# Issue order of the last int8 products in a two-layer vision tower: half 0 moved behind the last projection

## The diff under test

The two products of half 0 leave pass 3 on TensorE. They are issued right behind its last projection, ahead of the matmuls on ones. ScalarE's two row scalings of them move to between the centring steps of half 1. GpSimd's four multiplications and four additions for half 0 move behind both of its square roots and its part of the quantisation of half 1. Both products of half 1 now come behind the transposes; VectorE alone scales all four tiles of half 1 and adds `h` to them. The stores are issued in the order pair 0, tiles 4 and 5, pair 2, tiles 6 and 7. The amount of arithmetic is the same.

```diff
@@ uses_of_a
         if p < PASSES - 1:
             order += [("x", p, i) for i in range(HT)]
-        else:
-            order += [("product", 0, s) for s in range(D_OUT)]
...
-    for s in range(D_OUT):
-        order += [("int8", 1, 2 * s), ("int8", 1, 2 * s + 1), ("product", 1, s)]
+    order += [("product", 0, s) for s in range(D_OUT)]
+    order += [("int8", 1, i) for i in range(HT)]
+    order += [("product", 1, s) for s in range(D_OUT)]
@@ sync
-            for i in range(0, HT, 2):
+            def store_pair(i):
                 sp.wait_ge(y_ready, i + 2)
                 sp.dma_start(out[:, i:i + 2, :], y[:, i:i + 2, :]).then_inc(y_out, 16)
-            for i in range(HT, TILES):
-                if i % 2 == 0:
-                    sp.wait_ge(y_ready, HT + (i - HT) // 2 + 1)
-                else:
-                    sp.wait_ge(y_last, (i - HT) // 2 + 1)
+
+            def store_tile(i):
+                sp.wait_ge(y_last, i - HT + 1)
                 sp.dma_start(out[:, i, :], y[:, i, :]).then_inc(y_out, 16)
+
+            store_pair(0)
+            store_tile(HT)
+            store_tile(HT + 1)
+            store_pair(2)
+            store_tile(HT + 2)
+            store_tile(HT + 3)
@@ gpsimd, attention
                 if p < PASSES - 1:
                     split_all(p)
-                else:
-                    pool.wait_ge(act_emptied, A["scale", KD - 1] + 1)
-                    finish(0)
                 split_o(4)
                 split_o(5)
                 if p < PASSES - 1:
                     split_o(6)
                     split_o(7)
-                else:
-                    finish(2)
@@ gpsimd, end
             deviation(7, 0)
             quantise_first()
             deviation(8, 2)
-            finish_fourth()
-            finish_sixth()
+            pool.wait_ge(act_emptied, A["scale", KD - 1] + 1)
+            finish(0)
+            finish(2)
@@ tensor, attention
                 else:
-                    int8_product(0, 0)
-                    int8_product(0, 1)
                     attend(p, 2)
@@ tensor, end
+            int8_product(0, 0)
+            int8_product(0, 1)
             stay_warm()
             pe.wait_ge(first_quantised, 1)
             int8_transpose(1, 0)
             int8_transpose(1, 1)
-            int8_product(1, 0)
             for i in range(2, HT):
                 pe.wait_ge(last_quantised, i - 1)
                 int8_transpose(1, i)
+            int8_product(1, 0)
             int8_product(1, 1)
@@ scalar, attention
                 else:
-                    empty_product(0, 0)
-                    empty_product(0, 1)
                     exp(p, 3)
@@ scalar, end
             centre(7, 1, 0, 2)
             keep_h(0)
+            empty_product(0, 0)
             centre(8, 1, 2, HT)
+            empty_product(0, 1)
             empty_int8(1, 0, 2)
             keep_h(1)
-            act.wait_ge(scales_ready, 1)
-            act.activation(y[:, HT, :], filled(("product", 1, 0))[:, 0:D], ACT.Identity,
-                           scale=tscale[:, HT:HT + 1]).then_inc(act_emptied, 1)
             empty_int8(1, 2, 3)
@@ vector
             def add_h(i):
-                settle()
+                dve.wait_ge(dve_step, done[0] - TILES + 1 + i)
                 dve.wait_ge(h_kept, i - HT + 1)
                 dve.tensor_tensor(y[:, i, :], y[:, i, :], h[:, i, :], ALU.add).then_inc(y_last, 1)
...
             turned_last()
-            dve.wait_ge(act_emptied, A["product", 1, 0] + 1)
+            dve.wait_ge(act_full, A["product", 1, 0] + 1)
+            dve.wait_ge(scales_ready, 2)
+            step(scaled(0, 0))
             step(scaled(0, 1))
-            add_h(HT + 1)
-            dve.wait_ge(scales_ready, 2)
             dve.wait_ge(act_full, A["product", 1, 1] + 1)
-            scaled(1, 0).then_inc(last_scaled, 1)
+            step(scaled(1, 0))
             step(scaled(1, 1))
-            add_h(HT + 3)
+            for i in range(HT, TILES):
+                add_h(i)
```

More of the change, by code:

```diff
@@ L289, in build @@
         last_columns = sem("last_columns")
-        last_scaled = sem("last_scaled")
         y_rows = sem("y_rows")
@@ L458, in quantise_first @@
                     .then_inc(first_quantised, 1)
[L460 to L472, removed]
             def attention(p, normalised):
@@ L1235, in _ @@
             keep_h(0)
+            empty_product(0, 0)
             centre(8, 1, 2, HT)
+            empty_product(0, 1)
             empty_int8(1, 0, 2)
             keep_h(1)
-            act.wait_ge(scales_ready, 1)
-            act.activation(y[:, HT, :], filled(("product", 1, 0))[:, 0:D], ACT.Identity,
-                           scale=tscale[:, HT:HT + 1]).then_inc(act_emptied, 1)
             empty_int8(1, 2, 3)
-            assert emptied[0] == len(A) - 2
+            assert emptied[0] == len(A) - 1 - D_OUT
         @block.vector
```

## The program it belongs to

```
xn    = (h - mean(h)) * rstd                 # per token
s_row = max(|xn|) / 127                      # per token
xq    = clip(round(xn / s_row), -127, 127)
s_col = max(|rhs|) / 127                     # per output column
rq    = clip(round(rhs / s_col), -127, 127)
out   = (xq @ rq) * s_row * s_col + h
```

## The kernel as it stood

| | |
|---|---|
| time, median of 3 runs | 296.05 us (295.38 to 296.12) |
| the profiled execution's own time | 295.9 us |
| its span in the trace | 294.0 us |
| PE busy | 283.9 us (97%) |
| DVE (VectorE) busy | 223.0 us (76%) |
| ACT (ScalarE) busy | 170.4 us (58%) |
| POOL (GpSimd) busy | 101.4 us (35%) |
| granted TensorE clock, mean | 0.999 of full speed |

### One profiled run, no edit

The page is one execution under the profiler, slowest core; times in us unless marked ns, Lnnn a source line. Parts: engine busy times, 40 slices in busy tenths (PEclk is TensorE's granted clock), DMA queues, the critical chain, the costliest instruction groups (busy, mean ns, idle before and its releaser), DMA issues.

```text
span 294.0 us, 7992 instructions
## 1 busy us (share of the span) xinstructions
PE 283.9 (97%) x3427; PEld 241.9 (82%) x3430; DVE 223.0 (76%) x440; ACT 170.4 (58%) x304; POOL 101.4 (35%) x114
## 2 busy tenths in 40 slices
PE   8998999999999999999999999999999999999992
PEld 7997878788898788898888878888898978878891
DVE  0589969999758887970478597999962879976766
ACT  3567766755644357737377634666737364678332
POOL 4120270307333203436132310409534110577842
PEclk9999999999999999999999999999999999999999
DMA  7999200000000000310480000000000000000102
GB/s 223 408 403 410 83 2 2 3 2 2 0 4 0 2 1 3 104 43 2 138 329 0 0 2 3 0 2 2 2 2 2 0 2 0 6 0 4 57 18 71
DMA packets 6771, 17.22 MB, mean 59 GB/s; under 512 B 1360, under 2 KB 3024, under 8 KB 6224
## 3 DMA queue, kind: packets, MB, share of 16 engines
q1 hardware_dynamic: 6736, 16.71, 15.5%
HBM read 15.66 MB, written 1.05 MB: 57 GB/s over the span
## 4 chain that ended last, share of the span: by engine, by line
PE 70%; DVE 14%; issue 6%; ACT 3%; POOL 2%; DMA 2%; SPq 2%; DVEq 0%; POOLq 0%
PE banks L598 42%; PE banks L666 5%; PE dslot L713 5%; PE dslot L701 5%; PE dslot L702 4%; PE dslot L644 4%; DVE kept L1509 3%; DVE pt L1545 3%; PE dslot L737 2%; DMA pos<-pos_dram 2%; POOL rstd L401 2%; SPq L363 2%; PE banks L568 1%; DVE patch_lo L1418 1%; DVE rowmax L1521 1%
## 5 line engine op out<-in xcount | busy, mean ns | idle before, releaser
L598 PE MATMUL banks<-xt,wqkv 128*128 128x512 f32 x384 | 91.7, 394 | 0.4 <-ACT ot_hi L1005 0.4
L598 PEld LDWEIGHTS banks<-xt,wqkv 128*128 128x128 f32 x384 | 71.7, 188 | 16.7 <-ACT ot_hi L1005 0.8
L598 PE MATMUL banks<-wqkv,xt 128*128 128x512 f32 x192 | 50.7, 403 | 0.7 <-DVE wqkv L1386 0.7
L1545 DVE STREAM_TRANSPOSE pt<-work 32x512 f32<-32x512 f32 x64 | 45.0, 703 | 1.2
L598 PEld LDWEIGHTS banks<-wqkv,xt 128*128 128x128 f32 x192 | 35.0, 188 | 8.9 <-DVE wqkv L1386 0.9
L483 POOL TENSOR_TENSOR ot_lo<-early,ot_hi 128x512 fp32r<-128x512 f32 x16 | 20.9, 1323 | 59.9 <-ACT ot_hi L1005 59.9
L483 POOL TENSOR_TENSOR ot_lo<-ot_full,ot_hi 128x512 fp32r<-128x512 f32 x14 | 18.4, 1338 | 45.1 <-ACT ot_hi L1005 45.1
L1513 DVE TENSOR_TENSOR work<-dslot,alibi 32x512 f32<-32x512 f32 x32 | 22.0, 687 | 14.0 <-PE dslot L644 13.1
L702 PE MATMUL dslot<-wo_lo,ot_hi 128*128 128x256 f32 x128 | 30.5, 279 | 0.0
L1509 DVE COPY_PREDICATED kept<-keep,dslot 32x512 f32<-32x512 uint32 x32 | 23.7, 739 | 8.4 <-PE dslot L644 5.5
L401 POOL TENSOR_TENSOR rstd<-veps,mhalf 128x4 f32<-128x4 f32 x7 | 10.9, 1560 | 49.1 <-DVE veps L1282 49.1
(11 more groups left out here) (172 smaller groups left out, 534.2 us busy)
## 6 DMA issues: line engine op xcount, KB each, us to landing
work<-wqkv_dram SPq DMA_DIRECT2D x6, 512.0 KB, 11.2
early<-wqkv_dram SPq DMA_DIRECT2D x6, 512.0 KB, 5.6
ot<-w_dram SPq DMA_DIRECT2D x2, 1024.0 KB, 16.1
early<-first_dram SPq DMA_DIRECT2D x6, 256.0 KB, 4.4
early<-patches_dram SPq DMA_DIRECT2D x2, 768.0 KB, 7.2
wo<-wo_dram SPq DMA_DIRECT2D x1, 1024.0 KB, 16.0
early<-wo_dram SPq DMA_DIRECT2D x1, 1024.0 KB, 10.1
early<-patches_dram SPq DMA_DIRECT2D x3, 256.0 KB, 5.3
```

Source lines behind the costliest of these rows:

```text
L598: mm = pe.matmul(out, lhsT(a, k), rhs(b, k), start=((k, a, b) == terms[0]), stop=((k, a, b) == terms[-1]))
L1545: last = dve.transpose(pt[rows, q % 2, :, near], S[rows, q % 2, :, :])
```

## Forecast, written ahead of the run

Mid-pass, VectorE's chain bounds, gain 0; at the end, a chain of small steps with VectorE last. VectorE's end moves from 291.69 to about 293.5 us, 1.8 us later, taken as 1.5: 297.5 us, range 296.3 to 298.7.

## On the chip

New time over old: 1.0114, so slower.

The kernel became slower: 299.41 us (298.70 to 299.98) against 295.94 us (295.38 to 296.12), a ratio of 1.0114 with a 95% interval of 1.0102 to 1.0127, so 3.47 us more. The profiled execution took 299.47 us, with a span of 297.7 us against 294.0.

What follows compares the result with a forecast made beforehand.

Steps and rivals of the forecast that it cites:

- 1.4 us of further work of VectorE behind it: Kernel's end: after the last product VectorE scales two tiles (0.88 us) and adds h four times (2.6 us), ending about 293.5 us.
- less 0.3 us: VectorE's end: 1.8 us later than before, taken as 1.5 us because additions may be shorter once GpSimd is done.
- The step that failed first: Kernel's end: half 0 products delay TensorE about 1 us, partly hidden by VectorE's quantisation; last product at about 290.0, not 289.59 us.
- the possibility that GpSimd slows VectorE: VectorE's last additions of h: they may be shorter than 0.66 us each once GpSimd is done.
- The additions: VectorE's end: h added four times where it was added once, at 0.66 us each, 2.6 us.
- The case named for "not slower": End: additions about 0.4 us each, VectorE's wait fully recovered; VectorE near 291.9, total 296.2 us; chances 0.06 faster, 0.12 within 0.3%.
- The store behind VectorE's end: Kernel's end: last store took 2.3 us before, from VectorE's end at 291.69 us to the span's end at 294.0 us.
- GpSimd's own end: Kernel's end: eight operations of about 0.75 us behind the second square root, 6.0 us, ending 292.6 us, with a pair to store.
- The middle of the last pass: Last attention pass: removing 1.05 us of half 0 products only lengthens TensorE's wait about 1 us; gain 0.

## Looking back

### Why the direction was right and the size was wrong

The prediction was 297.5 us, slower; the kernel took 299.41 us against 295.94 before, 3.47 us more where 1.5 were forecast. That it came out slower was in part luck. The forecast was made up of 0.4 us on the last product and 1.4 us of further work of VectorE behind it, less 0.3 us; that further work came to 0.14 us. The two things that did make the kernel slower, GpSimd's hold on VectorE's quantisation and the crowded queue of stores, were not in it.

**The main cause: GpSimd beside VectorE.** The change puts GpSimd's eight operations on half 0 beside VectorE's quantisation of the last two tiles, which is on the chain that ends last. There GpSimd holds VectorE up: the two pairs of VectorE operations took 1.31 and 1.54 us instead of 0.62 and 0.49, and everything behind them came about 2 us later. With those eight operations left out and every other engine's order kept, the kernel took 297.23 us and the pairs 0.62 and 0.49 us, so 2.2 of the 3.5 us are theirs, the slower last products at half clock included. (By the traces, from the first statistics of half 1 to the end of the span, it is 2.8 of 3.9 us: 17.05 us in the changed kernel, 14.25 without the eight operations, 13.11 before.) With the same operations made to wait until the quantisation was done, the quantisation was fast and VectorE's four additions took 3.23 instead of 1.42 us, at 299.38 us in all.

The Trainium skill, page "SBUF — State Buffer", section "Who interferes with whom", says that VectorE shares one of its port pairs with GpSimd as an exclusive lock, held for a whole instruction, and that VectorE operations with two SBUF inputs or in a two-port mode contend for it, while those with at most one SBUF input outside such a mode do not. The traces agree, though none shows the mode in which an operation ran: quantisation (one input, SBUF to SBUF) went from 0.35 to 0.70 and from 0.29 to 0.81 us apiece and the additions (two SBUF inputs) from 0.42 to 0.86 us, but the scalings out of PSUM kept their 0.48 us beside GpSimd; and a VectorE operation with two SBUF inputs of two elements per partition, 0.16 us alone, took 0.53 us and ended at 286.76 us, with GpSimd's first multiplication (286.02 to 286.74). The kernel before could have told: one of its VectorE operations on two elements took 0.17 us with GpSimd idle and 0.60 us beside it.

**The step that failed first** is the one that put the end of the last product at about 290.0 us. It counted the products of half 0 in front on TensorE and took VectorE's quantisation to hide part of them, at its old length. The trace has 292.13 us: the quantisation ended 2.14 us later against the first statistics of half 1, and the last product another 0.64 us later behind it, at half the clock. TensorE's queue was not the limit: the first transposes moved from 285.75 to 286.41 us and nothing followed from that; with half 0 back in the middle the kernel took 297.22 us, the same as with GpSimd's operations alone left out. The limit was VectorE. The prediction had put the possibility that GpSimd slows VectorE on the additions alone, where it did not occur.

**The additions were over-sized.** They were taken at 0.66 us each, 2.6 us for four. They took 1.42 us for four, as GpSimd was done at 291.72 us, before they began at 292.95. The 0.66 us of the trace before (291.03 to 291.69) was itself a time beside GpSimd (290.69 to 291.41). This error hid more than half of the first one.

**The case named for "not slower" met one of its two conditions.** It asked for additions of about 0.4 us each, which came (0.35 us each), and for the wait between half 1's tiles to come back in full, so that VectorE would end 1.9 us behind the last product. That did not come: it took 2.24 us, against 2.10 before, and 2.26 us with only the half 1 part of the change. Its time of 296.2 us does not follow from the forecast's own numbers either: GpSimd's end at 292.6 us, 2.3 us of store and 2 us from the span to the time give about 296.9 us.

**The store behind VectorE's end was under-sized.** The forecast carried over the 2.3 us from VectorE's end to the span's end; they became 3.3 us. Each issue of a store takes SyncE 0.4 to 0.5 us. With all additions at the very end, one every 0.35 us, and the store of tiles 2 and 3 put between those of tiles 5 and 6, five issues were to be made from 293.40 us on, and the last one left at 295.76, 1.4 us after its data. With only the half 1 part of the change the kernel took 297.22 us, with the pair's store ahead as well 296.64 us, and with tiles 4 and 5 finished ahead of tiles 6 and 7 as well 296.07 us, a ratio of 1.0006 (0.9997 to 1.0015) to the kernel before. So nearly all of the half 1 part's 1.3 us is the queue's; VectorE finishing all four tiles ends it 0.2 us later in the trace, which the time does not show. The Trainium skill, page "DMA: Bandwidth & Descriptors", section "Issuing engines are not separate DMA queues", says that the sequencer's time to initiate a transfer is usually small relative to the transfer; here it was 0.45 us each and, five in a row at the very end, on the path.

**GpSimd's own end was 0.9 us earlier than sized and decided nothing.** 292.6 us was forecast for its last operation, 291.72 us came, and the store of its second pair then waited in the queue behind tiles 4 and 5.

**The middle of the last pass was judged rightly in its sum, in one detail not.** No gain was forecast from taking 1.05 us of products away, and the stretch gave 0.15 us. It was to lengthen TensorE's wait ahead of the last attend by about 1 us; that wait was 0.46 us, where it had been 0.48, and a wait of 0.69 us for ScalarE appeared ahead of the attend before it. The 0.15 us is one VectorE multiplication, which had run beside GpSimd and fell from 0.85 to 0.69 us, the same effect with the other sign: it took 0.83 to 0.86 us in all four traces with GpSimd's work on half 0 in the middle and 0.69 us in all four without.

**The clock was a small part, and its size in the time is open.** TensorE stood idle for 2.1 us because the quantisation was late, the granted clock fell from 1.00 to 0.50 (2.4 to 1.2 GHz) at 290 us, after one more us in which it was busy for 0.61, and the eight last matmuls took 1.92 us. With nine matmuls on ones put into the gap the clock stayed up and the stage was about 0.6 us shorter in the trace, but the median, 299.39 us, did not move. Of the changed kernel's own four executions, three had a mean granted clock of 0.987 or 0.988 and took 299.35 to 299.98 us, and one had 0.998 and took 298.70 us, which points to 0.6 us or more; the two findings do not agree, and nothing here decides between them. The forecast had no term for it.

### What to carry to other kernels

Before work is moved onto an engine that looks idle, read what its neighbour does in those microseconds: GpSimd work on SBUF placed beside VectorE's SBUF-only operations can more than double them (0.29 to 0.81 us), and beside VectorE operations that read PSUM it did not here. Durations taken from a trace carry the contention of their own neighbourhood, so compare the same operation in several places before using it as a price. At a kernel's end, count the issues of the stores as instructions of a serial engine (0.4 to 0.5 us each here), finish tiles in an order that spreads them, and issue ready stores first.

### What the runs showed of the hardware that was not expected

- A VectorE operation with two elements per partition took 0.53 us instead of 0.16 us: it ended only with the GpSimd instruction that was running beside it.
- The hold-up goes both ways: GpSimd's pairs took 1.77 us instead of 1.4 us beside VectorE's additions, while those additions went from 1.42 to 3.23 us.
- Two small changes of order at the end, with the same arithmetic on the same engines, are worth about 1 us together (297.22 to 296.07 us; 0.96 us in the traces), with VectorE ending at the same place, 10.97 and 10.98 us behind the first statistics: what moved are SyncE's issues of the stores.
